# A graph network kernel: the first relational layer's products are made inside the node stage, four windows behind it

## The chip, the cores and the metric

The kernel runs on one core of a Trainium2 chip. The metric is the device time of one launch in microseconds (us), the median of several runs. Before the change it is 5022.82 us.

## What is computed

Two graph layers over 3125 nodes with 128 features and 100000 edges, each with a residual and a layer norm. Cut to what matters here:

```python
h = x @ W_lin + b_lin
msg = h[col] + (edge_attr @ W_edge + b_edge)
aggr = relu(segment_sum(msg, row, num_segments=N))
x1 = _layernorm(x + aggr)                      # the node stage makes this

def rgcn_conv(x, src, dst, etype, W, root, bias):      # three times, the first on x1
    seg = dst * r + etype
    h = (segment_sum(x[src], seg) / maximum(cnt, 1)).reshape(n, r, -1)
    return einsum('nrf,rfo->no', h, W) + x @ root + bias

out = _layernorm(x1 + rgcn_conv(relu(rgcn_conv(relu(rgcn_conv(x1, W1)), W2)), W3))
```

The kernel multiplies first and sums later: a relational layer begins with y = x W for all 8 edge types (W is 128 x 1024 then), and the edges gather rows of y.

## The kernel before

The nodes lie in 25 windows of 128 (NW = 25). The program runs once through these stages, each engine in the order in which its code is written, with semaphores between the engines:

1. sorting the edges, and summing edge data by window (`general` on TensorE, `take_chunk` on VectorE). This ends near 2545 us of the profile.
2. the node stage, window by window. For window w, `stage_sums` (ScalarE) copies the sums to `win_st`; `turn_sums` (TensorE) transposes them to a PSUM bank, in two transposes; `copy_turned_sums` (ScalarE, two copies) brings them back as `hT`; `node_sums` (TensorE) multiplies by W_lin and by the edge weights; `add_node_sums` (VectorE) adds x and takes the statistics; `root_of_window_var` (ScalarE) takes the square root; `norm_window` (VectorE) writes the normed window to `nodes` and counts `h_made`. `staggered` interleaves these functions: in step s it calls each with window s less its delay. For the steps in the middle it emits a hardware loop of four steps.
3. three relational layers. Each has a y stage, a message stage (`turn_picks`, `make_msgs`) and a summing stage (`relational`). In the y stage TensorE, per window, transposes the window of `nodes` or `h` (L1043), and multiplies it by 128 x 1024 weights as two matmuls of 512 columns into two PSUM banks (L806, the helper `whole`). ScalarE copies the transposed window to `kept_hT` (L641, the helper `copy`), and one of the two banks to `y_of`; VectorE copies the other (L1572). Two pairs of banks take turns, so the copies run beside the next window's matmuls. All 25 windows are written out in code.

A matmul of f32 data shows in the trace as two MATMUL rows, so the y of a window is four rows of 128x512, and `node_sums` is two of L1028 and two of L1029. A transpose is one row.

The lines of stage 2: L1021 and L1022 `turn_sums`, L1028 and L1029 `node_sums`, L731 the root, L1550 to L1556 `add_node_sums`, L1561 and L1564 `norm_window`. What ties the engines together there: `node_sums` of window w waits for `n_copied` of w (ScalarE) and for `n_taken` of w - 1, the first instruction of `add_node_sums` (VectorE).

Of the kernel before, what the change touches and what calls it, by code (L numbers as in the profile page):

```python
# [47 lines left out]
def gnn_resnorm(nc, x, src, dst, edge_attr, edge_type, W_lin, b_lin, W_edge, b_edge, W1, root1, b1,  # L48
# [62 lines left out]
    with ctx:  # L111
# [133 lines left out]
        at += SPH * BLK * R * 3  # L245
        w_sum = words(y_sb, at, SPH * BLK)
        at += SPH * BLK
        win_st = words(y_sb, at, 2 * SUM).rearrange("p (b f) -> p b f", b=2)
        at += 2 * SUM
        hT = words(y_sb, at, NB * P).rearrange("p (b m) -> p b m", b=NB)  # L250
        at += NB * P
        assert at <= pairs_at - 2 * NS, at


# [62 lines left out]
        a_sel = take(2 * BLK * P, F16).rearrange("p (b k m) -> p b k m", b=4, k=BLK)  # L317
        a_pick = take(2 * BLK * P).rearrange("p (b m) -> p b m", b=2)
        a_out = take(4 * BLK * D).rearrange("p (b f) -> p b f", b=4)
        at = late  # L320
        rows = take(RB * BLK * D).rearrange("p (b f) -> p b f", b=RB)
        b_sel = take(2 * BLK * P).rearrange("p (b k m) -> p b k m", b=2, k=BLK)
# [73 lines left out]
            for i in range(n // turns * turns, n):  # L396
                body(i, i % turns, i // turns)

        def staggered(eng, n, stages):

            last = n + max(delay for _, delay in stages)
            begin, end = -(-(last - n + NB) // NB) * NB, n // NB * NB
            assert begin <= end and all(delay >= -1 for _, delay in stages) and n % NB == 1

            def step(s):
                for body, delay in stages:
                    if 0 <= s - delay < n:
                        body(s - delay, (s - delay) % NB, (s - delay) // NB)

            for s in range(min(delay for _, delay in stages), begin):  # L410
                step(s)
            with eng.Fori(begin // NB, end // NB) as j:
                for b in range(NB):
                    for body, delay in stages:
                        body(NB * j + (b - delay), (b - delay) % NB, j + (b - delay) // NB)
            for s in range(end, last):
                step(s)
# [218 lines left out]
        def _(act):  # L636
# [94 lines left out]
                nc.scalar.activation(rstd[:, b:b + 1], mv[:, 2 * b + 1:2 * b + 2], ACT.Sqrt, bias=eps[:, 0:1]  # L731
                                     ).then_inc(S["sd_made"], 1)

            staggered(act, NW, ((copy_turned_sums, 0), (stage_sums, -1), (root_of_window_var, 1)))

            for l in range(3):
                for w in range(NW + 1):
                    if w < NW:
                        act.wait_ge(S["h_turned"], l * NW + w + 1)
                        copy(kept_hT[:, w * P:(w + 1) * P], ps[:, w % 2, 0:P], ACT.Relu if l else ACT.Copy  # L740
                             ).then_inc(S["h_copied"], 1)
                    if w:
                        act.wait_ge(S["y_made"], l * NW + w)
                        copy(y_of[:, 0:R // 2, w - 1, :], ps[:, 2 + 2 * ((w - 1) % 2), :].rearrange(
                            "p (r f) -> p r f", f=D)).then_inc(S["y_taken_act"], 1)

                def copy_pick(g, b, n):
                    par = b % 2
                    act.wait_ge(S["a_turned"], g + (l * AG + 1))
                    wait_used(act, S["a_made"], g + (l * AG - 1))  # L750
                    copy(a_pick[:, par, :], A_TRN[par]).then_inc(S["a_copied"], 1)

                def take_odd(g, b, n):
                    if b % 2:
                        act.wait_ge(S["a_made"], g + (l * AG + 1))
                        wait_used(act, stored[b], 16 * n + stored_before(l, b))
                        copy(a_out[:, b, :], ps[:, 2 + b, :]).then_inc(S["a_taken_act"], 1)

                in_turns_ahead(act, AG, copy_pick, take_odd, 4)
                if l == 0:  # L760
                    act.wait_ge(S["neg_made"], 1)
                for b in range(4):
                    act.wait_ge(stored[b], stored_before(l + 1, b))

                def square_of(s, b, n):
                    wait_used(act, S["b_picked_act"], s + (l * NS - 1))
                    copy(square[:, b % 2, :], iota[:, :], ACT.Square, bias=neg_lo[:, ds(s, 1)]
                         ).then_inc(S["b_squared"], 1)

                def pick_last(s, b, n):  # L770
                    act.wait_ge(S["b_squared"], s + (l * NS + 1))
                    wait_used(act, S["b_used"], s + (l * NS - 1))
                    copy(b_sel[:, b % 2, BLK - 1, :], square[:, b % 2, :], ACT.Relu, bias=slot_w[:, ds(s * BLK + (BLK - 1), 1)],
                         scale=neg_w[:, ds(s, 1)]).then_inc(S["b_picked_act"], 1)

                in_turns_led(act, NS, square_of, pick_last, RB, 1)
                if l < 2:
                    act.wait_ge(S["b_used"], NS * (l + 1))
                    for b in range(DVE_BANKS, ACC):
                        n = min(512, NW * D - 512 * b)  # L780
                        copy(h[:, 512 * b:512 * b + n], ps[:, b, 0:n]).then_inc(S["h_made_act"], 1)
# [6 lines left out]
        def _(pe):  # L788
# [241 lines left out]
                                 stop=True).then_inc(S["n_made"], 1)  # L1030

            pe.wait_ge(S["a_coded"], 1)
            staggered(pe, NW, ((turn_sums, 0), (node_sums, 0)))

            for l in range(3):
                if l:
                    pe.wait_ge(S["h_made_act"], (ACC - DVE_BANKS) * l)
                for w in range(NW + 1):
                    if w < NW:

                        pe.wait_ge(S["h_made"], w + 1 if l == 0 else NW + DVE_BANKS * l)
                        wait_used(pe, S["h_copied"], l * NW + w - 1)
                        nc.tensor.transpose(ps[:, w % 2, 0:P], (h if l else nodes)[:, w * D:(w + 1) * D], ident[:, :]  # L1043
                                            ).then_inc(S["h_turned"], 1)
                    if w:
                        pe.wait_ge(S["h_copied"], l * NW + w)
                        pe.wait_ge(S["y_taken_act"], l * NW + w)
                        pe.wait_ge(S["y_taken_dve"], l * NW + w)
                        for q in range(2):
                            m = whole(ps[:, 2 + 2 * ((w - 1) % 2) + q, :], kept_hT[:, (w - 1) * P:w * P],  # L1050
                                      w_rel[:, l, 512 * q:512 * (q + 1)])
                        m.then_inc(S["y_made"], 1)
# [48 lines left out]
        def _(dve):  # L1101
# [462 lines left out]
                v.tensor_scalar(at, at, mv[:, 2 * b:2 * b + 1], rstd[:, b:b + 1], ALU.subtract, ALU.mult  # L1564
                                ).then_inc(S["h_made"], 1)

            staggered(dve, NW, ((add_node_sums, 1), (norm_window, 1)))

            for l in range(3):
                for w in range(NW):  # L1570
                    dve.wait_ge(S["y_made"], l * NW + w + 1)
                    v.tensor_copy(y_of[:, R // 2:R, w, :], ps[:, 3 + 2 * (w % 2), :].rearrange("p (r f) -> p r f", f=D)  # L1572
                                  ).then_inc(S["y_taken_dve"], 1)

                def pick_slots(g, b, n):
                    par = b % 2
                    wait_used(dve, S["a_turned"], g + (l * AG - 3))
                    v.tensor_tensor(a_sel[:, b, :, :], iota1_h[:, :].unsqueeze(1).to_broadcast([P, BLK, P]),  # L1578
                                    a_code[:, ds(g * BLK, BLK)].unsqueeze(2).to_broadcast([P, BLK, P]), ALU.is_equal
                                    ).then_inc(S["a_picked"], 1)  # L1580

                def take_even(g, b, n):
                    if b % 2 == 0:
                        dve.wait_ge(S["a_made"], g + (l * AG + 1))
                        wait_used(dve, stored[b], 16 * n + stored_before(l, b))
                        v.tensor_copy(a_out[:, b, :], ps[:, 2 + b, :]).then_inc(S["a_taken_dve"], 1)  # L1586

                in_turns_led(dve, AG, pick_slots, take_even, 4, 3)
                for b in range(4):
                    dve.wait_ge(stored[b], stored_before(l + 1, b))  # L1590

                def weighted_one_hots(s, b, n):
                    wait_used(dve, S["b_used"], s + (l * NS - 1))
                    for k in range(BLK - 1):
                        m = v.tensor_scalar(b_sel[:, b % 2, k, :], iota[:, 0:P], slot_lo[:, ds(s * BLK + k, 1)],  # L1595
                                            slot_w[:, ds(s * BLK + k, 1)], ALU.is_equal, ALU.mult)
                    m.then_inc(S["b_picked"], 1)

                in_turns(dve, NS, weighted_one_hots, RB)
                dve.wait_ge(S["b_used"], NS * (l + 1))  # L1600
                if l < 2:
                    for b in range(DVE_BANKS):
                        v.tensor_copy(h[:, 512 * b:512 * (b + 1)], ps[:, b, :]).then_inc(S["h_made"], 1)
# [45 lines left out]
```

## Time and profile before

| what | value |
|---|---|
| median of 3 runs | 5022.82 us (5019.01 to 5030.74) |
| the profiled execution's own time | 5020.19 us |
| its span, from first to last instruction | 5018.4 us |
| busy: TensorE, VectorE, ScalarE, GpSimd | 80%, 67%, 43%, 49% of the span |
| mean granted TensorE clock | 0.904 of 2.4 GHz |
| node stage | 2545.5 to about 2600.5 us |
| first y stage | about 2600.5 to 2651 us |

Busy time is a union of the engine's instructions. The clock is 1.00 at 2.4 GHz and 0.50 at 1.2 GHz. Times in the rows are microseconds from the span's start. In a timeline row, the number in brackets is how long the engine was idle before the row, with what ended the wait.

### The profile page before, as it was taken

To read this page: it belongs to the slowest core of one execution; us is meant where nothing else is said; L and a number is where in the kernel's file an instruction comes from. 1 tells how busy PE (TensorE), PEld (TensorE's weight loads), DVE (VectorE), ACT (ScalarE), POOL (GpSimd) and SP (SyncE) were. 2 spreads that over 40 slices of the span, in tenths; PEclk is the share of its full clock that TensorE was granted. 3 is DMA by queue.
4 is the path that set the end of the run, shared out by engine and by line. 5 is a ranking of instruction groups with operands and counts; after the bars stand their busy time and mean duration, and the time that the engine had idled before them with its cause. 6 is when DMAs were issued, how large, how long until landed. Compare 5 with 4: busy or idle time off the path is not lost.

```text
span 5018.4 us, 118298 instructions
## 1 busy us (share of the span) xinstructions
PE 4026.0 (80%) x30835; PEld 3143.1 (63%) x30836; DVE 3343.5 (67%) x8053; ACT 2157.8 (43%) x5004; POOL 2442.9 (49%) x2369
## 2 busy tenths in 40 slices
PE   4588888888866665566678889999889999888997
PEld 2455555555545544445547777776777776777776
DVE  8847666666667777777745665665665765666667
ACT  0024444444421111111135555774555775555675
POOL 2877777777017777777710003770000773000575
PEclk9559888888988789988769999999999999999999
DMA  1111111111013233333214555773555773555676
GB/s 43 39 47 44 48 44 46 47 44 41 2 47 77 76 77 77 79 77 77 75 9 142 170 171 172 208 208 96 172 172 166 205 208 111 172 172 172 188 208 180
DMA packets 672518, 553.38 MB, mean 110 GB/s; under 512 B 158723, under 2 KB 584885, under 8 KB 672462
## 3 DMA queue, kind: packets, MB, share of 16 engines
q0 software_dynamic: 111712, 277.47, 19.6%
q1 hardware_dynamic: 560750, 275.24, 18.9%
q8 instruction: 26, 0.43, 0.0%
q14 instruction: 30, 0.25, 0.0%
HBM read 307.55 MB, written 244.94 MB: 110 GB/s over the span
## 4 chain that ended last, share of the span: by engine, by line
PE 55%; POOL 15%; issue 14%; DVE 10%; DMA 4%; DVEq 1%; ACT 0%; POOLq 0%; SPq 0%; ACTq 0%
PE ps L806 25%; PE ps L803 23%; POOL y_sb L617 13%; DMA mid<-msgs,block_idx 4%; PE ps L1062 4%; POOL mid L629 2%; DVE mid L1419 2%; DVE y_sb L1229 1%; DVE mid L1393 1%; PE ps L901 1%; DVE mid L1229 1%; DVE mid L1383 1%; DMA y_sb<-in_x_dram,idx_st 0%; DVE y_sb L1259 0%; PE ps L1028 0%
## 5 line engine op out<-in xcount | busy, mean ns | idle before, releaser
L803 PE MATMUL ps<-mid 128*128 128x128 f32 (+3 forms) x8452 | 1493.2, 311 | 251.6 <-DVE mid L1419 160.0
L641 ACT ACTIVATE mid<-ps 128x512 f32<-128x512 f16 (+4 forms) x2484 | 1085.0, 464 | 1204.1 <-PE ps L803 496.7
L629 POOL DMA_INDIRECT mid<-msgs,block_idx x750 | 716.5, 955 | 1746.3 <-DMA msgs<-mid 1499.5
L803 PEld LDWEIGHTS ps<-mid 128*128 128x128 f32 (+3 forms) x8452 | 911.6, 168 | 524.8 <-issue 278.4
L806 PE MATMUL ps<-y_sb,mid 128*128 x6552 | 945.8, 287 | 133.4 <-issue 130.2
L606 POOL DMA_INDIRECT slot_rows<-y_sb,row_st x784 | 916.1, 1169 | 269.4 <-issue 229.5
L617 POOL DMA_INDIRECT y_sb<-in_x_dram,idx_st x808 | 792.6, 981 | 475.2 <-issue 249.9
L806 PEld LDWEIGHTS ps<-y_sb,mid 128*128 128x128 f32 x6552 | 793.9, 191 | 259.1 <-issue 213.8
L1595 DVE TENSOR_SCALAR mid<-iota,slot_lo,slot_w 128x128 f32<-128x128 f32 x2250 | 666.5, 378 | 312.1 <-PE ps L803 301.9
L806 PE MATMUL ps<-y_sb 128*128 128x193 f32 x1616 | 413.1, 409 | 293.0 <-DVE mid L1521 188.2
L641 ACT ACTIVATE y_sb<-ps 128x512 bf16<-128x512 f16 (+2 forms) x375 | 205.1, 554 | 1002.3 <-PE ps L983 873.0
L1586 DVE COPY mid<-ps 128x512 f32<-128x512 f32 x411 | 284.9, 693 | 482.6 <-PE ps L806 482.6
L806 PEld LDWEIGHTS ps<-mid 100*128 100x128 f32 (+2 forms) x1884 | 369.7, 216 | 301.7 <-ACT mid L641 108.7
L806 PEld LDWEIGHTS ps<-y_sb 128*128 128x128 f32 x1616 | 335.1, 236 | 314.9 <-DVE mid L1521 238.8
L1578 DVE TENSOR_TENSOR mid<-iota_h,a_code 128x512 f16<-128x512 f16 x819 | 525.5, 683 | 0.0
L803 PE MATMUL ps<-y_sb 128*100 128x50 f16 (+2 forms) x3886 | 494.9, 250 | 12.5 <-DVE y_sb L1229 12.5
L806 PE MATMUL ps<-mid 100*128 100x50 f32 (+2 forms) x1884 | 446.9, 331 | 59.0 <-DVEq L1300 48.6
L641 ACT ACTIVATE mid<-zeros,slot_w 128x128 f32<-128x128 f32 x750 | 371.2, 495 | 206.7 <-PE ps L803 172.1
L1521 DVE TENSOR_TENSOR mid<-mid,ps 128x193 f32 x808 | 286.3, 354 | 196.8 <-PE ps L806 67.6
L1419 DVE TENSOR_SCALAR mid<-iota_h,mid 128x1000 bf16<-128x1000 f16 x784 | 384.1, 551 | 0.8 <-PE ps L803 0.8
L641 ACT ACTIVATE zeros<-iota,zeros 128x128 f32<-128x128 f32 x750 | 300.8, 401 | 106.1 <-DMA msgs<-mid 11.4
L1383 DVE TENSOR_TENSOR mid<-ps,y_sb 128x204 f32<-128x204 f32 x196 | 72.3, 369 | 378.3 <-PE ps L806 378.3
(243 smaller groups left out, 3504.5 us busy)
## 6 DMA issues: line engine op xcount, KB each, us to landing
msgs<-mid SPq DMA_DIRECT2D x819, 256.0 KB, 2.3
y_sb<-slot_rows SPq DMA_DIRECT2D x101, 268.0 KB
y_sb<-in_edge_attr_dram SPq DMA_DIRECT2D x54, 256.0 KB
y_sb<-in_x_dram,idx_st POOLq DMA_INDIRECT x808, 2.5
slot_rows<-y_sb,row_st POOLq DMA_INDIRECT x784
mid<-msgs,block_idx POOLq DMA_INDIRECT x750, 3.7
y_sb<-in_edge_attr_dram SPq DMA_DIRECT2D x44, 224.0 KB
mid<-in_L_gnn_W_dram SPq DMA_DIRECT2D x3, 512.0 KB
```

The lines of the kernel that those rows point to most:

```text
L606: nc.gpsimd.indirect_dma_start(out=slot_rows, out_offset=bass.IndirectOffsetOnAxis(ap=row_st[:, b, k:k + 1], axis=0), in_=stage[:, b, PAY ...
L617: nc.gpsimd.indirect_dma_start(out=slots[b][:, k, 0:D], out_offset=None, in_=x, in_offset=bass.IndirectOffsetOnAxis(ap=idx_st[:, b, k:k + ...
L629: nc.gpsimd.indirect_dma_start(out=rows[:, s % RB, :], out_offset=None, in_=msg_blocks, in_offset=bass.IndirectOffsetOnAxis(ap=block_idx[: ...
L641: return nc.scalar.activation(o, i, func, **kw)
L803: return nc.tensor.matmul(o, a, b, start=False, stop=False, skip_group_check=True)
L806: return nc.tensor.matmul(o, a, b, start=True, stop=True, skip_group_check=True)
L1062: t = nc.tensor.transpose(A_TRN[par][:, P * k:P * (k + 1)], a_sel[:, b, k, :], ident_h[:, :])
L1419: v.tensor_scalar(pick_hi[:, i, :], iota_h[:, 0:HI], hi_f[:, par, 4 * b + i:4 * b + i + 1], mult[:, ds(c, 1)], ALU.is_equal, ALU.mult).the ...
L1521: v.tensor_tensor(to, to, ps[:, (k // 2) % 2, SUM * (k % 2):SUM * (k % 2 + 1)], ALU.add).then_inc(S["tile_added"], 1)
L1578: v.tensor_tensor(a_sel[:, b, :, :], iota1_h[:, :].unsqueeze(1).to_broadcast([P, BLK, P]), a_code[:, ds(g * BLK, BLK)].unsqueeze(2).to_bro ...
L1586: v.tensor_copy(a_out[:, b, :], ps[:, 2 + b, :]).then_inc(S["a_taken_dve"], 1)
L1595: m = v.tensor_scalar(b_sel[:, b % 2, k, :], iota[:, 0:P], slot_lo[:, ds(s * BLK + k, 1)], slot_w[:, ds(s * BLK + k, 1)], ALU.is_equal, AL ...
```

## The change

The first layer's y is no longer a stage of its own. `staggered` gets new members: on TensorE `turn_nodes`, three windows behind, and `make_y`, four behind; on ScalarE `keep_turned` (three behind) and `take_y` (four behind); on VectorE `take_y` (four behind). The node stage so has 29 steps, of which 21 (steps 4 to 24) do both a window of nodes and a window of y. TensorE's steps are all written out (`rolled=False`); the copies of the first layer on ScalarE and VectorE, which were written out, stand in the hardware loop of four steps for the middle steps (8 to 23). The buffers `win_st` and `hT` move out of `y_sb`, which is now written meanwhile, into `mid`. Layers 2 and 3 stay as they were.

```diff
@@ -314,6 +314,10 @@
         at = late
+        win_st = take(2 * SUM).rearrange("p (b f) -> p b f", b=2)
+        hT = take(NB * P).rearrange("p (b m) -> p b m", b=NB)
+        assert at <= late + 2 * BLK * P
+        at = late
@@ -396,7 +396,7 @@
-        def staggered(eng, n, stages):
+        def staggered(eng, n, stages, rolled=True):
@@ -407,8 +407,10 @@
-            for s in range(min(delay for _, delay in stages), begin):
+            for s in range(min(delay for _, delay in stages), begin if rolled else last):
                 step(s)
+            if not rolled:
+                return
@@ -731,14 +733,23 @@
+            def keep_turned(w, b, n):
+                act.wait_ge(S["h_turned"], w + 1)
+                copy(kept_hT[:, ds(w * P, P)], ps[:, b % 2, 0:P]).then_inc(S["h_copied"], 1)
+
+            def take_y(w, b, n):
+                act.wait_ge(S["y_made"], w + 1)
+                copy(y_of[:, 0:R // 2, ds(w, 1), :].squeeze(2), ps[:, 2 + 2 * (b % 2), :].rearrange(
+                    "p (r f) -> p r f", f=D)).then_inc(S["y_taken_act"], 1)
+
-            staggered(act, NW, ((copy_turned_sums, 0), (stage_sums, -1), (root_of_window_var, 1)))
+            staggered(act, NW, ((copy_turned_sums, 0), (stage_sums, -1), (root_of_window_var, 1), (keep_turned, 3),
+                                (take_y, 4)))
@@ -1030,17 +1041,32 @@
-            staggered(pe, NW, ((turn_sums, 0), (node_sums, 0)))
+            def turn_nodes(w, b, n):
+                pe.wait_ge(S["h_made"], w + 1)
+                wait_used(pe, S["h_copied"], w - 1)
+                nc.tensor.transpose(ps[:, b % 2, 0:P], nodes[:, w * D:(w + 1) * D], ident[:, :]
+                                    ).then_inc(S["h_turned"], 1)
+
+            def make_y(w, b, n):
+                pe.wait_ge(S["h_copied"], w + 1)
+                pe.wait_ge(S["y_taken_act"], w + 1)
+                pe.wait_ge(S["y_taken_dve"], w + 1)
+                for q in range(2):
+                    m = whole(ps[:, 2 + 2 * (b % 2) + q, :], kept_hT[:, w * P:(w + 1) * P],
+                              w_rel[:, 0, 512 * q:512 * (q + 1)])
+                m.then_inc(S["y_made"], 1)
+
+            staggered(pe, NW, ((turn_sums, 0), (node_sums, 0), (turn_nodes, 3), (make_y, 4)), rolled=False)
@@ -1564,10 +1590,16 @@
+            def take_y(w, b, n):
+                dve.wait_ge(S["y_made"], w + 1)
+                v.tensor_copy(y_of[:, R // 2:R, ds(w, 1), :].squeeze(2),
+                              ps[:, 3 + 2 * (b % 2), :].rearrange("p (r f) -> p r f", f=D)
+                              ).then_inc(S["y_taken_dve"], 1)
 
-            staggered(dve, NW, ((add_node_sums, 1), (norm_window, 1)))
+            staggered(dve, NW, ((add_node_sums, 1), (norm_window, 1), (take_y, 4)))
```

In each engine's part, the loop over windows of a relational layer then runs only for layers 2 and 3 (`range(NW + 1 if l else 0)`).

TensorE's order before, at the end of the node stage, where its last window is followed by the first windows of y (the names are those of the buffers; in brackets the semaphores waited for):

```order
L1021 MATMUL ps<-ident,y_sb 128x128 [waits n_staged]
L1022 MATMUL ps<-ident,y_sb 65x128
L1028 MATMUL ps<-w_lin,y_sb 128x128 [waits n_taken,n_copied]
L1029 MATMUL ps<-w_ea,y_sb 128x128
L1043 MATMUL ps<-ident,mid 128x128 [waits h_made] x2
L806 MATMUL ps<-mid 128x512 [waits y_taken_dve,y_taken_act,h_copied]
L806 MATMUL ps<-mid 128x512
```

TensorE's order in the changed kernel, one whole step of the middle and the start of the next (L1032 and L1033 are `turn_sums`, L1039 and L1040 `node_sums`, L1047 `turn_nodes`, L817 `make_y`):

```order
L1032 MATMUL ps<-ident,mid 128x128 [waits n_staged]
L1033 MATMUL ps<-ident,mid 65x128
L1039 MATMUL ps<-w_lin,mid 128x128 [waits n_taken,n_copied]
L1040 MATMUL ps<-w_ea,mid 128x128
L1047 MATMUL ps<-ident,mid 128x128 [waits h_copied,h_made]
L817 MATMUL ps<-mid 128x512 [waits y_taken_dve,y_taken_act,h_copied]
L817 MATMUL ps<-mid 128x512
L1032 MATMUL ps<-ident,mid 128x128 [waits n_staged]
L1033 MATMUL ps<-ident,mid 65x128
L1039 MATMUL ps<-w_lin,mid 128x128 [waits n_taken,n_copied]
```

The matmuls of y now stand between one window's node sums and the next window's.

ScalarE's order before, one step of the node stage ahead of its loop (L641 with 128x128 and 65x128 is `copy_turned_sums`, with 128x193 `stage_sums`):

```order
L641 ACTIVATE y_sb<-ps 128x128 [waits n_made,n_turned]
L641 ACTIVATE y_sb<-ps 65x128
L641 ACTIVATE y_sb<-mid 128x193 [waits n_turned]
L731 ACTIVATE rstd<-mv,eps 128x1 [waits bn_step]
L641 ACTIVATE y_sb<-ps 128x128 [waits n_made,n_turned]
```

ScalarE's order in the changed kernel, one step at the same place:

```order
L643 ACTIVATE mid<-ps 128x128 [waits n_made,n_turned]
L643 ACTIVATE mid<-ps 65x128
L643 ACTIVATE mid<-mid 128x193 [waits n_turned]
L733 ACTIVATE rstd<-mv,eps 128x1 [waits bn_step]
L643 ACTIVATE mid<-ps 128x128 [waits h_turned]
L643 ACTIVATE y_sb<-ps 128x4x128 [waits y_made]
L643 ACTIVATE mid<-ps 128x128 [waits n_made,n_turned]
```

The copy of y, which waits for `y_made`, now stands directly ahead of the next window's `copy_turned_sums`.

## Rows read from the trace of the kernel before

**Rows 1.** The page, part 4: the chain that ended last, by engine.

```profile
PE 55%; POOL 15%; issue 14%; DVE 10%; DMA 4%; DVEq 1%; ACT 0%; POOLq 0%; SPq 0%; ACTq 0%
```

**Rows 2.** Busy time by stretch: node stage, first y stage (the header names the columns).

```profile
core 0: us, PE busy (x) PEld busy (x) DVE busy (x) ACT busy (x) POOL busy (x), PEclk, DMA share, GB/s
2545.50:2600.50 55.00, 40.94 (x149) 31.04 (x150) 30.17 (x120) 25.16 (x99) 0.00 (x0) 0.50 0.00 0
2600.50:2651.00 50.50, 48.90 (x128) 21.62 (x126) 18.51 (x31) 19.21 (x51) 0.00 (x0) 0.93 0.00 1
```

**Rows 3.** Timeline of TensorE, two late steps of the node stage.

```profile
2595.97 0.63 PE L1029 MATMUL ps<-w_ea,y_sb 65*128 65x128 f32 x2
...
2597.56 0.79 PE L1028 MATMUL ps<-w_lin,y_sb 128*128 128x128 f32 x2 [0.53 <-ACT y_sb L641]
2598.14 0.63 PE L1029 MATMUL ps<-w_ea,y_sb 65*128 65x128 f32 x2
2598.57 0.42 PE L1021 MATMUL ps<-ident,y_sb 128*128 128x128 f32 x1
...
2599.73 0.79 PE L1028 MATMUL ps<-w_lin,y_sb 128*128 128x128 f32 x2 [0.53 <-ACT y_sb L641]
```

**Rows 4.** Timeline of ScalarE in the same steps.

```profile
2597.86 0.29 ACT L731 ACTIVATE rstd<-mv,eps 128x1 f32<-128x1 f32 x1
2599.24 0.44 ACT L641 ACTIVATE y_sb<-ps 128x128 f32<-128x128 f32 x2 [1.09 <-PE ps L1022]
```

**Rows 5.** Timeline of VectorE in the same steps; the last row is outside the loop.

```profile
2596.76 0.29 DVE L1550 SCALAR_TENSOR_TENSOR mid<-ps,mid 128x128 f32 x1 [0.20 <-PE ps L1029]
...
2597.64 0.18 DVE L1556 BATCH_NORM_AGGREGATE mv<-stats 128x2 f32<-128x6 f32 x1
2598.19 0.16 DVE L1561 RECIPROCAL rstd<-rstd 128x1 f32<-128x1 f32 x1 [0.36 <-ACT rstd L731]
2598.39 0.35 DVE L1564 TENSOR_SCALAR mid<-mid,mv,rstd  x1
2598.82 0.29 DVE L1550 SCALAR_TENSOR_TENSOR mid<-ps,mid 128x128 f32<-128x128 f32 x1
```

**Rows 6.** Timeline of TensorE: node sums of window 4; first two windows of y.

```profile
2555.95 0.79 PE L1028 MATMUL ps<-w_lin,y_sb 128*128 128x128 f32 x2 [0.53 <-ACT y_sb L641]
...
2602.60 3.78 PE L806 MATMUL ps<-mid 128*128 128x512 f32 x4 [1.22 <-ACT mid L641]
...
2606.38 2.25 PE L806 MATMUL ps<-mid 128*128 128x512 f32 x4
```

**Rows 7.** Timeline of TensorE, ScalarE and VectorE, late in the y stage.

```profile
2645.18 1.88 PE L806 MATMUL ps<-mid 128*128 128x512 f32 x4
2646.91 0.27 PE L1043 MATMUL ps<-ident,mid 128*128 128x128 f32 x1
...
2645.27 0.60 ACT L641 ACTIVATE y_sb<-ps 128x512 f32<-128x512 f32 x1 [1.06 <-PE ps L806]
2645.77 0.27 ACT L641 ACTIVATE mid<-ps 128x128 f32<-128x128 f32 x1
...
2647.11 0.69 DVE L1572 COPY y_sb<-ps 128x512 f32<-128x512 f32 x1 [1.14 <-PE ps L806]
...
2650.65 0.69 DVE L1572 COPY y_sb<-ps 128x512 f32<-128x512 f32 x1 [1.03 <-PE ps L806]
```

**Rows 8.** Timeline of VectorE in the message stage: what follows a copy.

```profile
2654.45 0.69 DVE L1586 COPY mid<-ps 128x512 f32<-128x512 f32 x1 [0.70 <-PE ps L806]
2655.06 0.68 DVE L1578 TENSOR_TENSOR mid<-iota_h,a_code 128x512 f16<-128x512 f16 x1
```

**Rows 9.** Busy time by stretch, elsewhere, in the columns of rows 2.

```profile
260.00:290.00 30.00, 30.00 (x64) 15.89 (x64) 19.08 (x63) 2.52 (x9) 22.68 (x25) 0.50 0.19 54
...
2000.00:2015.00 15.00, 8.29 (x73) 6.55 (x69) 10.91 (x32) 2.69 (x7) 11.34 (x13) 1.00 0.34 88
...
2150.00:2170.00 20.00, 12.68 (x86) 10.44 (x86) 14.68 (x43) 3.19 (x7) 15.35 (x16) 0.83 0.32 80
```

More of the change, by code:

```diff
@@ L247, in gnn_resnorm @@
         at += SPH * BLK
[L248 to L251, printed above, removed]
         assert at <= pairs_at - 2 * NS, at
@@ L732, in root_of_window_var @@
                                      ).then_inc(S["sd_made"], 1)
-            staggered(act, NW, ((copy_turned_sums, 0), (stage_sums, -1), (root_of_window_var, 1)))
+            def keep_turned(w, b, n):
[7 more added lines that the diff above has]
+                                (take_y, 4)))
             for l in range(3):
-                for w in range(NW + 1):
+                for w in range(NW + 1 if l else 0):
                     if w < NW:
                         act.wait_ge(S["h_turned"], l * NW + w + 1)
-                        copy(kept_hT[:, w * P:(w + 1) * P], ps[:, w % 2, 0:P], ACT.Relu if l else ACT.Copy
-                             ).then_inc(S["h_copied"], 1)
+                        copy(kept_hT[:, w * P:(w + 1) * P], ps[:, w % 2, 0:P], ACT.Relu).then_inc(S["h_copied"], 1)
                     if w:
@@ L1037, in _ @@
                     pe.wait_ge(S["h_made_act"], (ACC - DVE_BANKS) * l)
-                for w in range(NW + 1):
+                for w in range(NW + 1 if l else 0):
                     if w < NW:
-                        pe.wait_ge(S["h_made"], w + 1 if l == 0 else NW + DVE_BANKS * l)
+                        pe.wait_ge(S["h_made"], NW + DVE_BANKS * l)
                         wait_used(pe, S["h_copied"], l * NW + w - 1)
-                        nc.tensor.transpose(ps[:, w % 2, 0:P], (h if l else nodes)[:, w * D:(w + 1) * D], ident[:, :]
+                        nc.tensor.transpose(ps[:, w % 2, 0:P], h[:, w * D:(w + 1) * D], ident[:, :]
                                             ).then_inc(S["h_turned"], 1)
@@ L1565, in norm_window @@
                                 ).then_inc(S["h_made"], 1)
-            staggered(dve, NW, ((add_node_sums, 1), (norm_window, 1)))
+            def take_y(w, b, n):
[4 more added lines that the diff above has]
+            staggered(dve, NW, ((add_node_sums, 1), (norm_window, 1), (take_y, 4)))
             for l in range(3):
-                for w in range(NW):
+                for w in range(NW if l else 0):
                     dve.wait_ge(S["y_made"], l * NW + w + 1)
```

## The prediction

> **What bounds the kernel now.** I first read the chain that ended last: TensorE holds 55% of it [rows 1], so the kernel is a sequence of stages most of which end by TensorE. What the change can move is read from its two stages. By stretches [rows 2], the node stage lasts 55.0 us at a granted clock of 0.50 with TensorE busy 40.9 us, and the first y stage 50.5 us at 0.93 with TensorE busy 48.9 us. GpSimd and the DMA queues do nothing in either, so only three engines are to be watched. The node stage is a loop of waits at the low clock; the y stage is TensorE's own work, nearly all at the high one.
>
> In a step of the node stage, TensorE starts the node sums at 2597.56 and again at 2599.73, a period of 2.17 us [rows 3]. In it the four node sums take 1.01 us (to 2598.57), the two transposes of the next window follow, ScalarE starts its two copies at 2599.24 and needs 0.44 us [rows 4], and 0.05 us later TensorE goes on. TensorE waits 0.53 us in a period. From the node sums of window 4 at 2555.95 [rows 6] to those of window 24 at 2599.73 are 20 periods, 43.8 us.
>
> In the y stage, a window begins at 2645.18 and its matmuls end at 2646.91: 1.73 us, and with the transpose that stands between two windows 1.83 us [rows 7]. The copies of y start 0.19 us after TensorE goes on (2647.11 against 2646.91) and are hidden: 0.69 us on VectorE, 0.60 us on ScalarE, against 1.83. At the low clock the first window took 3.78 us [rows 6]; the second took 2.25 us where later ones take 1.88, so the clock rose in it, some 4.3 us after dense work began at 2602.60. From the last window's node sums at 2599.73 to the start of the last copy at 2650.65 are 50.9 us. The stretch that the change touches is then 43.8 + 50.9 = **94.7 us**.
>
> **The change, part by part.** No arithmetic goes away: TensorE still has 25 windows of y at 1.83 us. What can be won is the waiting of the node stage, and the low clock in it. But the new code lets y lie under the waits only in part, and this is the point of the forecast. In a step TensorE does node sums, then the transpose, then y, then the next window's `turn_sums`; the next node sums wait for ScalarE's `copy_turned_sums`, and this now stands behind ScalarE's copy of y, which waits for the end of that y. So each step has a round trip that nothing covers but the two transposes of `turn_sums`.
>
> One step at the high clock:
> - node sums: 1.01 us at the low clock, of which 0.16 is the first load of weights. The matmuls halve: 0.43, and about 0.09 for the load: 0.52.
> - transpose and y of a window: 1.83.
> - end of y to the start of its copy: 0.19.
> - ScalarE: the next instruction starts 0.50 us after the copy of y does (2645.77 against 2645.27) [rows 7]; the two copies of the sums 0.44; to TensorE 0.05. Sum 0.99.
> - VectorE has a path of the same kind, since the node sums also wait for `n_taken`: the copy of y, then the first instruction of `add_node_sums`. A copy lets its successor start after 0.61 us [rows 8]; the addition is 0.29 [rows 5], and 0.05: 0.95, just shorter.
> - together 0.52 + 1.83 + 0.19 + 0.99 = 3.53 us.
>
> In the hardware loop the copy of y has an address and a wait value out of registers. The price of such a wait shows in `add_node_sums`: in the loop it starts at 2596.76, 0.16 us after the node sums' end (2595.97 + 0.63), outside it at 2598.82, 0.05 us after 2598.14 + 0.63 [rows 3, 5]. So 0.11 us is added in the 16 looped steps: 3.64 us. The 20 periods from window 4 to window 24 cost 16 x 3.64 + 4 x 3.53 = 72.4 us.
>
> Other work in the step has room. After the start of the copies, VectorE needs 0.61 + 0.11 to reach `add_node_sums`; the aggregate starts 0.88 us after that (2597.64 against 2596.76) and ScalarE's root follows 0.22 us later, at 1.8; then `keep_turned` 0.27 us ends near 2.4; `norm_window` ends near 2.7 (its reciprocal 0.33 us after the root's start, its end 0.55 us after that) [rows 4, 5, 7]. All lie inside 3.5 us. The delays of three and four windows mean that `turn_nodes` and `make_y` find what they wait for done in the step before. If a later root delayed `keep_turned`, then `take_y` behind it on ScalarE would be late next, and that takes a delay of about 1 us.
>
> The start: steps 0 to 3 stay waits at the low clock. Step 3 adds one transpose, 0.21 us. Step 4 is dense. At the low clock a step is 1.01 + 3.63 (its transpose and y, 2606.38 less 2602.60 without the first load) + 0.25 + 0.99 = 5.88 us. Its dense run on TensorE, up to the next `turn_sums`, is 5.1 us. Before, the clock rose some 4.3 us into such work. If it rises so here, half of 4.3 is lost, 2.1; if it misses that step, half of 5.1 + 4.3, 4.7. I take 3.0.
>
> The tail: from the node sums of window 24 to the last copy are 0.52, four windows with transpose (7.32), one without (1.73), and 0.19: 9.8 us, at the high clock.
>
> Moving `win_st` and `hT` and writing out TensorE's loop cost nothing: same shapes, and register work on TensorE goes away, where it was under waits. If the written-out code had to be fetched late it would show as idle time of issue; the y stage, written out too, shows none.
>
> Sum: 0.2 + 72.4 + 3.0 + 9.8 = **85.4 us**, against 94.7: a gain of **9.3 us**. The message stage starts right after the last copies and waits for nothing else, so this reaches the end. The profiled execution took 5020.19 us, which gives 5010.9; it lies 2.6 us below the median of the runs shown, so the median should be about **5013.5 us**.
>
> Bounds of this case: without the loop's 0.11 and with the clock up at once, 0.2 + 70.6 + 2.1 + 9.8 = 82.7, a gain of 12. With VectorE's copy not overlapped (0.69 + 0.11 + 0.29 + 0.05 = 1.14 us), 0.25 for the drain and the late clock, a period is 3.74 and the sum 0.2 + 74.8 + 4.7 + 9.8 = 89.5, a gain of 5.
>
> **The rivals.**
>
> (A) *The clock does not hold; slower.* All of the forecast rests on periods at the high clock: at the low one a step costs 5.88 us, more than the 2.17 + 1.83 = 4.0 that it replaces. TensorE idles about 0.9 us in each step of 3.6. If half of the steps ran low, 20 x 4.76 + 0.2 + 9.8 = 105 us, 10 us slower; if all did, 0.2 + 117.6 + 19.3 = 137, 42 us slower (5065). It decides from about four low steps beyond those counted (9.3 / 2.3). For it: 260 to 290 us runs at 0.50 with TensorE busy all the time, and 2150 to 2170 at 0.83 with it busy 63% [rows 9], so the clock does fall and stay low under load here. Against it: at 2000 to 2015 it was granted 1.00 with TensorE busy 55% [rows 9]; and these same y matmuls raised it within two windows [rows 6] and kept it. In the new step TensorE is busy about 2.75 of 3.6 us. Chance 0.09.
>
> The Trainium skill (TensorE: Matmul & The Clock Gate, A second HAM failure mode: psum-queue depth-cycling) tells of a kernel that cycled through PSUM banks and idled shortly between groups of matmuls, so that its clock went up and down and it lost throughput by it. The new step has that shape. By that rule the sum would be nearer 105 us than 85; the rows above lean against it for gaps this short, and only the changed kernel's trace can settle it.
>
> (B) *The round trip is longer than the rows say; no change.* Nowhere in this trace does one wait go from TensorE over a copy and a second copy back to TensorE. With a period of 4.0 us, 0.2 + 80 + 3 + 9.8 = 93, a gain of 2. It speaks for it that two engines must both finish, and against it that each part was read from a row. Chance 0.08.
>
> (C) *The gain is lost behind*, because the message stage waits for something not moved. The rows show only copies of y ahead of it. Chance 0.02, and then no change.
>
> **How the numbers follow.** The forecast has a chance of 0.81, with its own range of gains 5 to 12 us. A measurement of this kernel can tell about 0.2% from no change, 10 us. My 9.3 lies just inside that, so the forecast splits: 0.36 faster by over 0.2%, 0.45 within it. (B) and (C) add 0.10 to "within"; (A) gives 0.08 slower and 0.01 within it (few low steps). To this I add 0.02 to slower, taken from "within", for the runs' own spread. The range takes in gains up to 12 and the spread of single runs (5019 to 5031), and on the slow side (B) and the mild end of (A): 5006 to 5023.
>
> **What would show it.** In the trace of the changed kernel: node sums at a steady period of 3.5 to 3.75 us from window 5 or 6 on, at a granted clock of 1.00; TensorE idle 0.7 to 1.0 us ahead of each, ended by ScalarE's copy or VectorE's addition; the copy of y starting 0.2 to 0.3 us after y ends; the last copy of y near 2641 us. Wrong would be: a clock between 0.50 and 0.95 over 2565 to 2640 (A); a period above 3.9 at 1.00, and what stands in it (B); the last copy early and the span the same (C).

## The result: 8.5 us faster, 0.17%

The changed kernel has a median of 5015.08 us (5004.78 to 5022.70, 20 runs), the kernel before 5023.19 us (5012.18 to 5030.74, 20 runs). The ratio of their runs is 0.9983, with a 95% interval of 0.9976 to 0.9990: 8.5 us less, between 5 and 12. The forecast was a gain of 9.3 us and a median of 5013.5.

The profiled execution took 5017.71 us (span 5016.0), only 2.5 us less than that of before. This is not the size of the change: stage 1, which the change does not touch, took longer in this execution. Its end, the first `turn_sums`, is at 2550.75 here and was at 2545.50 before; over the ten profiles of this study it lies between 2542.3 and 2550.8. So I measure the change by the stretch from the first `turn_sums` to the start of the last copy of the first y. It was 105.15 us (2545.50 to 2650.65 [rows 7]) and is 97.05 (2550.75 to 2647.80): **8.1 us less**. What lies behind it took 2367.8 us before and 2368.2 after.

The stretches of the changed kernel, in the columns of rows 2 (busy time and number of instructions on TensorE, its weight loads, VectorE, ScalarE, GpSimd; then the granted clock):

```profile
2545.50:2556.00 10.50, 4.26 (x18) 2.98 (x18) 5.64 (x20) 3.37 (x10) 0.00 (x0) 0.50 0.00 0
...
2565.00:2640.00 75.00, 55.32 (x224) 30.53 (x223) 37.94 (x120) 34.00 (x119) 0.00 (x0) 1.00 0.00 1
```

From 2565 to 2640 the clock is 1.00 throughout, with TensorE busy 74% of the time. Its timeline where the steps become dense (start, duration, and in brackets the idle time before and what ended it):

```profile
2559.61 0.63 PE L1040 MATMUL ps<-w_ea,mid 65*128 65x128 f32 x2
2560.03 0.42 PE L1047 MATMUL ps<-ident,mid 128*128 128x128 f32 x1
...
2561.41 0.80 PE L1039 MATMUL ps<-w_lin,mid 128*128 128x128 f32 x2 [0.53 <-ACT mid L643]
...
2562.64 3.00 PE L817 MATMUL ps<-mid 128*128 128x512 f32 x4
2565.48 0.27 PE L1032 MATMUL ps<-ident,mid 128*128 128x128 f32 x1
...
2566.71 0.46 PE L1039 MATMUL ps<-w_lin,mid 128*128 128x128 f32 x2 [0.86 <-ACT mid L643]
```

The first y takes 3.00 us, where it took 3.78 before [rows 6] and 1.88 later on: the clock rises in it. The period (from one window's node sums to the next's) is 5.30 us from 2561.41 on, then 3.59 (2566.71 to 2570.30). One step in the hardware loop, all engines:

```profile
2594.97 0.27 PE L1032 MATMUL ps<-ident,mid 128*128 128x128 f32 x1
...
2595.27 0.60 ACT L643 ACTIVATE y_sb<-ps 128x512 f32 x1 [1.43 <-PE ps L817]
2595.30 0.69 DVE L1595 COPY y_sb<-ps 128x512 f32 x1 [1.16 <-PE ps L817]
2595.76 0.43 ACT L643 ACTIVATE mid<-ps 128x128 f32<-128x128 f32 x2
2595.91 0.28 DVE L1576 SCALAR_TENSOR_TENSOR mid<-ps,mid 128x128 f32 x1
...
2596.34 0.46 PE L1039 MATMUL ps<-w_lin,mid 128*128 128x128 f32 x2 [0.99 <-DVE mid L1576]
2596.64 0.39 PE L1040 MATMUL ps<-w_ea,mid 65*128 65x128 f32 x2
...
2596.97 1.88 PE L817 MATMUL ps<-mid 128*128 128x512 f32 x4
...
2598.69 0.27 PE L1032 MATMUL ps<-ident,mid 128*128 128x128 f32 x1
```

This is the round trip of the forecast. y ends where the next `turn_sums` begins (2594.97). ScalarE's copy starts 0.30 us later, its two copies of the sums end at 2596.19. VectorE's copy starts at 2595.30, its addition 0.61 later, and ends at 2596.19, too. TensorE goes on at 2596.34, 1.37 us after the end of y, of which the transposes cover little. The period is 3.70 to 3.73 us in the loop, and 3.84 to 3.87 in the three steps where the loop jumps back; these three lie above the 3.5 to 3.75 that the forecast named. The last copy of y is at 2647.80 and not near 2641, mostly because the node stage began 5.25 us later in this execution.

### The profile page after: what moved, and what is told of

The parts are those of the page before. It is cut to its first block, busy times and chain, and to the rows that moved or that the text cites. A ratio compares the mean times of both kernels' runs of the same rounds, so it can differ in the third digit from the quotient of the medians.

```text
span 5016.0 us, 118331 instructions
## 1 busy us (share of the span) xinstructions
PE 4038.6 (81%) x30835; PEld 3155.7 (63%) x30836; DVE 3354.4 (67%) x8053; ACT 2159.9 (43%) x5004; POOL 2452.6 (49%) x2369
## 4 chain that ended last, share of the span: by engine, by line
PE 52%; POOL 20%; issue 15%; DVE 8%; DMA 4%; DVEq 1%; ACT 0%; POOLq 0%; ACTq 0%; SPq 0%
PE ps L817 25%; PE ps L814 21%; POOL y_sb L619 11%; POOL slot_rows L608 6%; PE ps L1088 4%; DMA mid<-msgs,block_idx 3%; POOL mid L631 2%; DVE mid L1445 1%; DVE y_sb L1255 1%; DMA y_sb<-in_x_dram,idx_st 1%; DVE mid L1419 1%; PE ps L912 1%; DVE y_sb L1285 0%; DVE mid L1255 0%; PE ps L1107 0%
## 5 line engine op out<-in xcount | busy, mean ns | idle before, releaser
L643 ACT ACTIVATE mid<-ps 100x50 f32<-100x50 f32 (+5 forms) x2534 | 1095.8, 460 | 1173.7 <-PE ps L814 456.4
L608 POOL DMA_INDIRECT slot_rows<-y_sb,row_st x784 | 932.0, 1189 | 265.5 <-issue 236.6
L817 PE MATMUL ps<-y_sb,mid 128*128 x6552 | 946.0, 287 | 133.1 <-issue 128.8
L817 PEld LDWEIGHTS ps<-y_sb,mid 128*128 128x128 f32 x6552 | 794.1, 191 | 258.2 <-issue 207.3
L1627 DVE TENSOR_SCALAR mid<-iota,slot_lo,slot_w 128x128 f32<-128x128 f32 x2250 | 676.9, 381 | 302.5 <-PE ps L814 289.5
L817 PE MATMUL ps<-y_sb 128*128 128x193 f32 x1616 | 435.8, 423 | 264.8 <-DVE mid L1547 188.9
L643 ACT ACTIVATE y_sb<-ps 128x512 bf16<-128x512 f16 (+2 forms) x325 | 194.1, 597 | 980.4 <-PE ps L994 839.7
L817 PEld LDWEIGHTS ps<-mid 100*128 100x128 f32 (+2 forms) x1884 | 362.5, 213 | 308.0 <-ACT mid L643 127.0
L817 PEld LDWEIGHTS ps<-y_sb 128*128 128x128 f32 x1616 | 354.5, 249 | 286.5 <-DVE mid L1547 227.9
L814 PE MATMUL ps<-y_sb 128*100 128x50 f16 (+2 forms) x3886 | 507.7, 254 | 12.0 <-DVE y_sb L1255 11.9
L817 PE MATMUL ps<-mid 100*128 100x50 f32 (+2 forms) x1884 | 445.6, 329 | 71.9 <-DVEq L1326 48.8
```

Source lines behind the costliest of these rows:

```text
L608: nc.gpsimd.indirect_dma_start(out=slot_rows, out_offset=bass.IndirectOffsetOnAxis(ap=row_st[:, b, k:k + 1], axis=0), in_=stage[:, b, PAY ...
L643: return nc.scalar.activation(o, i, func, **kw)
L814: return nc.tensor.matmul(o, a, b, start=False, stop=False, skip_group_check=True)
L817: return nc.tensor.matmul(o, a, b, start=True, stop=True, skip_group_check=True)
```

## The experiments

All intervals are 95%, and all ratios are against runs of the kernel before on the same chip. The medians of those runs are 5021 to 5023 us. Since single runs of one kernel differ by 12 to 30 us, the periods and the stretch are read from each profile, and each is one execution.

| kernel | median, us | ratio to before | period in the middle | stretch |
|---|---|---|---|---|
| before | | 1 | 2.17 (nodes), 1.83 (y) | 105.15 |
| changed | 5015.08 | 0.9983 (0.9976 to 0.9990) | 3.71 | 97.05 |
| copies of y later | 5008.87 | 0.9971 (0.9959 to 0.9983) | 3.29 | 88.96 |
| `turn_sums` earlier | 5016.17 | 0.9999 (0.9978 to 1.002) | 3.93 | 101.94 |
| both | 4993.63 | 0.9941 (0.9920 to 0.9963) | 2.49 | 72.35 |
| both, all written out | 4991.17 | 0.9941 (0.9927 to 0.9954) | 2.49 | 72.70 |
| before, wait filled | 5013.63 | 0.9985 (0.9973 to 0.9997) | 1.88 to 2.26 (nodes) | 101.30 |
| VectorE's copy later | 5011.31, one run | | 3.64 | 94.97 |
| ScalarE's copy later | 5014.16, one run | | 3.71 | 98.18 |
| changed, all written out | 5008.92, one run | | 3.59 | 95.10 |

**1. The copies of y one window later.** The step's copies on ScalarE and VectorE then take a y that is long made.

```diff
-            staggered(act, NW, (..., (keep_turned, 3), (take_y, 4)))
+            staggered(act, NW, (..., (keep_turned, 3), (take_y, 5)))
-            staggered(dve, NW, ((add_node_sums, 1), (norm_window, 1), (take_y, 4)))
+            staggered(dve, NW, ((add_node_sums, 1), (norm_window, 1), (take_y, 5)))
```

Expected: 

> The changed kernel with both copies of y one window later (delay 5, so a step's copies take the y that the step before made). My theory: the period of 3.71 us in the loop is y, the wait for its copies, the copies, then the two copies of the sums. With the copies of y out of that round trip, what is left is the transposes of turn_sums behind y (0.21, and 0.2 to land), 0.44 for ScalarE's copies, 0.05: a period of about 3.2 us, 20 x 0.5 = 9 to 10 us faster than the changed kernel, 17 us faster than the kernel before. Rival: the period is set by something else in the step (VectorE's statistics, the drain of y), and it stays at 3.6 to 3.7.

Measured: 0.9971 (9 to 21 us less than before), and in the trace a period of 3.29 us where I expected 3.2. The stretch is 16.2 us shorter than before and 8.1 shorter than in the changed kernel, though the clock rose later here (first dense period 5.81 us). With a delay of 5 `staggered` loops only the steps 12 to 23; TensorE's period is 3.29 on both sides of step 12, so this does not bear on it. TensorE's wait is now the one named, behind `turn_sums` (timeline of this kernel):

```profile
2590.85 0.27 PE L1032 MATMUL ps<-ident,mid 128*128 128x128 f32 x1
...
2591.27 0.43 ACT L643 ACTIVATE mid<-ps 128x128 f32<-128x128 f32 x2 [0.79 <-PE ps L1033]
...
2591.76 0.49 PE L1039 MATMUL ps<-w_lin,mid 128*128 128x128 f32 x2 [0.53 <-ACT mid L643]
```

From the end of y (2590.85) to the node sums are 0.91 us instead of 1.37. So the copies of y do set the period of the changed kernel; the rival (something else in the step) falls.

**2. `turn_sums` ahead of y, the copies as they were.**

```diff
-            staggered(pe, NW, ((turn_sums, 0), (node_sums, 0), (turn_nodes, 3), (make_y, 4)), rolled=False)
+            staggered(pe, NW, ((node_sums, 0), (turn_sums, -1), (turn_nodes, 3), (make_y, 4)), rolled=False)
```

Expected: 

> The changed kernel with turn_sums of the next window ahead of the step's transposes and y on TensorE; the copies of y stay where they are. My theory: the two transposes lay under the wait, so taking them out of it wins nothing, or costs their 0.21 us, since they now stand in the dense part: period 3.7 to 3.9 us in the loop, 0 to 4 us slower than the changed kernel, 4 to 8 us faster than the kernel before. Rival: the transposes and their landing are on the round trip, and the period falls to 3.3 us or less.

Measured: a period of 3.93 us in the loop, 0.22 more than in the changed kernel, which is the two transposes; the stretch is 4.9 us longer than in the changed kernel and 3.2 shorter than before, each about 1 us past the worse end of what I expected. Of the 4.9, 0.6 lie in the first dense period (5.88 us against 5.30), where the clock rose later. The ratio 0.9999 (0.9978 to 1.002) would not tell by itself; one of the 12 runs took 5069.40 us at a mean granted clock of 0.786, a run that was not traced. The transposes lay under the wait.

**3. Both edits.**

Expected: 

> Both edits at once: the copies of y a window later, and turn_sums ahead of y. My theory: no wait of TensorE is left between y and the next node sums, so the period falls to TensorE's own work (0.43 + 0.21 + 1.83 = 2.5 us) or to VectorE's 2.6 us (0.61 for the copy of y, 1.98 from the addition to the end of the norm): 20 x 1.1 = 22 us faster than the changed kernel, 30 us (0.6%) faster than the kernel before. Rival: a wait that I have not seen takes its place, and the period stays over 3 us.

Measured: 0.9941, 30 us less than before (19 to 40), with a stretch of 72.35 us. The stretch by itself explains 33. TensorE has no wait left (timeline, then busy time by stretch):

```profile
2597.12 0.38 PE L1039 MATMUL ps<-w_lin,mid 128*128 128x128 f32 x2
...
2597.89 1.88 PE L817 MATMUL ps<-mid 128*128 128x512 f32 x4
2599.62 0.38 PE L1039 MATMUL ps<-w_lin,mid 128*128 128x128 f32 x2
```

```profile
2565.00:2609.00 44.00, 44.00 (x195) 26.88 (x194) 31.48 (x106) 27.90 (x106) 0.00 (x0) 1.00 0.00 1
```

The node sums (0.45 us from 2597.12 to 2597.57), three transposes (0.32, to 2597.89) and y (1.73) fill the 2.50 us. VectorE has hardly more room: in this execution its copies of y start at 2595.33, 2597.80 and 2600.28, 2.47 us apart, so its chain of copy, addition, statistics and norm is within 0.02 us of TensorE's own work. Against the changed kernel, the first edit alone wins 8 us of the stretch and the second alone loses 5; together they win 25. The next node sums wait for two things behind the end of y: the copies, and the transposes with what hangs on them. Each edit takes out one.

**4. The kernel before, its wait filled.** Two matmuls per step that nothing reads, behind `turn_sums`:

```diff
                 nc.tensor.transpose(ps[0:EA1, 6, P:2 * P], win_st[:, b % 2, D:SUM], ident[:, :]
                                     ).then_inc(S["n_turned"], 1)
+                for q in range(2):
+                    whole(ps[:, 4, 0:384], ident_h[:, :], iota_h[:, 0:384])
```

Expected: 

> The kernel before with two more matmuls of 384 columns in each step of the node stage, into a PSUM bank that nothing reads, which fill TensorE's wait; the results are the same. It separates the clock from the overlap. If the low clock was what the node stage paid for, the filled stage runs at a granted clock of 1.00 with a period of about 1.4 to 1.5 us instead of 2.17: 25 x 0.7 = 15 to 19 us faster than the kernel before, more than the change itself brought. If the clock does not rise, the time stays within 2 us of the kernel before; if the added matmuls are on the path, it is up to 10 us slower.

Measured: the clock did rise, but the stretch fell by only 3.9 us, a quarter of what I expected; the ratio of 0.9985 (1.5 to 14 us less) holds that. The busy time by stretch of this kernel, and TensorE's timeline in its node stage:

```profile
2552.00:2576.00 24.00, 14.76 (x96) 10.29 (x96) 13.93 (x58) 12.63 (x49) 0.00 (x0) 0.99 0.00 0
2576.00:2580.00 4.00, 3.94 (x16) 2.94 (x16) 2.53 (x11) 1.51 (x7) 0.00 (x0) 0.57 0.00 0
2580.00:2600.00 20.00, 12.05 (x79) 8.42 (x78) 12.27 (x51) 9.09 (x39) 0.00 (x0) 1.00 0.00 1
```

```profile
2586.06 0.46 PE L1030 MATMUL ps<-w_lin,y_sb 128*128 128x128 f32 x2 [0.65 <-DVE mid L1552]
...
2587.93 0.46 PE L1030 MATMUL ps<-w_lin,y_sb 128*128 128x128 f32 x2 [0.65 <-DVE mid L1552]
```

At the high clock the period is 1.88 us, not 1.4, and TensorE now waits for VectorE. One window's addition, statistics, reciprocal and norm form a chain, which took 1.98 us in the kernel before (2596.76 to 2598.74 [rows 5]). I had left it out. So the low clock cost the node stage 0.2 to 0.3 us a window and not 0.7. The high clock did not hold throughout: it was 0.50 for 3.4 us from 2576.2 on, after steps in which TensorE had waited 0.65 to 1.03 us of 1.88 to 2.26, and again from 2600.1 to 2606.9, at the start of y. From the first `turn_sums` to the last node sums the filled kernel is 4.8 us shorter than before; from there to the last copy of y it is 0.9 longer. The clock in the node stage alone is worth about 4 us of the stretch.

**5 and 6. One of the two copies later.** Each is one of the two lines of experiment 1.

Expected, VectorE's: 

> VectorE alone takes its half of y one window later; ScalarE stays as in the changed kernel. In the changed kernel both ways from the end of y to the next node sums (ScalarE: copy of y, two copies of the sums; VectorE: copy of y, addition) end within 0.05 us of each other. My theory: freeing one leaves the other, so the period in the loop stays 3.65 to 3.71 us; only the steps where the loop jumps back, 3.87 us where VectorE comes late, fall to the same, 0.5 to 1 us in all. Rival: VectorE alone holds the round trip, and the period falls by 0.2 us or more. Read from the trace, since the time cannot tell 1 us.

Expected, ScalarE's: 

> The mirror: ScalarE alone takes its half of y one window later, VectorE stays. My theory: the period stays 3.6 to 3.7 us in the loop and about 3.85 at its jumps, with TensorE's waits now ended by VectorE's addition. Rival: ScalarE alone holds the round trip, and the period falls to 3.3 us.

Measured, with VectorE's later: 3.64 us in the loop, 3.55 ahead of it (3.59 in the changed kernel), and the jumps no longer show; the 20 periods are 2.0 us shorter (0.2 of it in the first, where the clock rises), where I expected 0.5 to 1. With ScalarE's later: 3.71, jumps 3.84 to 3.87, as in the changed kernel. TensorE's timeline, first the one with VectorE's copy later, then the other:

```profile
2598.47 0.49 PE L1039 MATMUL ps<-w_lin,mid 128*128 128x128 f32 x2 [0.88 <-ACT mid L643]
...
2602.12 0.49 PE L1039 MATMUL ps<-w_lin,mid 128*128 128x128 f32 x2 [0.88 <-ACT mid L643]
```

```profile
2596.62 0.46 PE L1039 MATMUL ps<-w_lin,mid 128*128 128x128 f32 x2 [0.98 <-DVE mid L1576]
...
2600.33 0.46 PE L1039 MATMUL ps<-w_lin,mid 128*128 128x128 f32 x2 [0.97 <-DVE mid L1576]
```

Two paths of nearly one length: VectorE's is the longer, by 0.07 us in the loop and 0.04 ahead of it, and ScalarE's takes over at once. Freed one by one they win 0.07 or nothing, together 0.42 (experiment 1).

**7. The changed kernel, all engines written out** (`rolled=False` on ScalarE and VectorE too).

Expected: 

> The changed kernel with ScalarE's and VectorE's steps written out, too, instead of looped. Theory: the looped copy of y waits on a value out of a register, which costs 0.11 us in each looped step, and the jumps cost 0.15 more: the period becomes 3.59 us throughout, 2.5 us less in the 20 periods. Rival: the 0.11 us comes from something else in the middle steps, and stays.

Measured: 3.59 us in every step, looped or not before; the stretch is 2.0 us shorter, though the clock rose later in this execution (first dense period 5.92 us against 5.30). So the loop costs 0.12 us a step and 0.15 more at a jump.

**8. Both edits, all written out.**

Expected: 

> The fastest form that the runs point to: copies of y a window later, turn_sums ahead of y, and all three engines written out. With the kernel that has the first two (period 2.47 us, 2.6 at the loop's jumps) TensorE's own work already fills the step, so writing out wins 0.5 to 1 us only: 30 us (0.6%) faster than the kernel before. Rival: the written-out code of three engines comes late from memory and the period grows.

Measured: 0.9941 (0.9927 to 0.9954), period 2.49, the same as with the loops, where one period of 2.60 was all that a jump cost; the 0.5 to 1 us that I expected does not show. The stretch is 0.35 us longer than in experiment 3, with a first dense period of 4.76 us against 4.35, so this form cannot be told from that one. The period did not grow, so the rival falls.

## Why the prediction was right, step by step

**The mechanism.** The *"round trip that nothing covers but the two transposes"* stands: experiment 1 shortened it by taking the copies out, experiment 2 showed that the transposes lay in its cover, and the two together took it away. Of the two paths, which I put at 0.99 us for ScalarE and 0.95 for VectorE, I had the wrong one as the longer. In the step shown above, VectorE's addition starts 0.61 us after its copy, lasts 0.28, and TensorE goes on 0.15 after its end: 1.04 us. I had taken 0.05 for this last part, which the rows show for ScalarE only (2599.24 + 0.44 to 2599.73 [rows 3, 4]) and which holds for ScalarE again in experiment 1 (2591.27 + 0.43 to 2591.76). So in all 20 dense steps from 2566.71 on TensorE waits for VectorE, whose addition ends 0.15 us before the node sums, while ScalarE's copies end 0.11 us or more before them; the row at 2566.71 names ScalarE, but its copies had ended 0.11 us earlier and were not what came last.

**The terms**, forecast and measured from the node sums of window 4 on (2561.41) to the last copy (2647.80):

- 20 periods without the clock's part: 72.4 forecast, 74.3 measured (2561.41 to 2637.47, 76.1, less 1.7). Outside the loop 3.59 against 3.53, in it 3.71 against 3.64. The excess is VectorE's handing over, 0.15 us and not 0.05; with VectorE's copy out of the path, experiment 5 shows 3.55 and 3.64, what I had summed for ScalarE's path. The jumps of the loop, three times 0.15, I had left out.
- the clock's late rise: 3.0 taken, 1.7 measured (the first dense period of 5.30 less 3.59). This term is in part luck: in experiments 6 and 7, whose first dense step does the same work, the clock rose later and that period was 5.92 us (a loss of 2.3), against my 5.88 for a whole step at the low clock.
- the tail: 9.8 forecast, 10.3 measured. TensorE lost 0.46 us once (y at 2642.22, where it would have followed at 2641.76), of which 0.30 show as idle, because `keep_turned` stood on ScalarE behind a root that came late:

```profile
2641.65 0.27 PE L1047 MATMUL ps<-ident,mid 128*128 128x128 f32 x1
2642.22 1.99 PE L817 MATMUL ps<-mid 128*128 128x512 f32 x4 [0.30 <-ACT mid L643]
```

```profile
2641.71 0.29 ACT L733 ACTIVATE rstd<-mv,eps 128x1 f32<-128x1 f32 x1 [1.09 <-DVE mv L1582]
2641.91 0.26 ACT L643 ACTIVATE mid<-ps 128x128 f32<-128x128 f32 x1
```

The forecast had named this order as the one that would be late next, and found about 1 us of room; that holds in the dense steps but not in the tail, where a step lasts 1.83 us.

- step 3's transpose: 0.2 forecast, 0.2 measured.

The sum is 86.6 against 85.4. The three misses (+1.9, -1.3, +0.5) leave 1.1 us, and with rounding 1.2; that the second offsets much of the first is luck. The gain in the stretch is 8.1 us against 9.3.

**Rival (A), the clock does not hold**, did not come. The granted clock was 1.00 over 2565 to 2640 with TensorE idle 0.85 to 1.14 us in every 3.6 to 3.9. The Trainium skill (TensorE: Matmul & The Clock Gate, A second HAM failure mode: psum-queue depth-cycling) tells of a kernel that went through PSUM banks and lost throughput as its clock went up and down with the short waits between: the changed kernel's trace shows no such fall in these 75 us. That is no rule for waits of about this length, since in experiment 4 the clock did fall for 3.4 us among waits of 0.65 to 1.03. The price I had put on a low step was right (5.92 us), so that about four of them would have taken the gain.

**Rival (B), a longer round trip**, came in a small part: 0.06 to 0.07 us a step, and 0.15 more at three jumps. **Rival (C)** did not come: the rest behind the stretch took 2367.8 us before and 2368.2 after.

**Where the gain comes from.** In the text above I said that what can be won is the waiting and the low clock. Experiment 4 sizes the second at about 4 us when the clock is raised alone. Experiment 3 shows what the first could have given: where the node stage of before had a wait of 0.53 us in each step, the changed kernel put a new one of 0.85 to 1.14 us. The gain of 8 us is what was left; 25 us more of the stretch lay in where `take_y` and `turn_sums` stand.

## What to carry to other kernels

When a piece of work is slid under another stage's waits, look at what stands behind it in each queue: here its copy stood directly ahead of the copy that the next step begins with, and the new round trip took 25 of the 33 us that the stretch could give. Consume a result one step later than it is made, and issue the next step's first link ahead of the long piece; do both, since each alone left the other chain in place. And when an engine waits for two others, compare the lengths of both paths before freeing one, with the handing over read from a row of each engine.

## What I had not expected of the hardware

- From the end of the last instruction that it waits for, TensorE's node sums start 0.15 us later when that is VectorE's addition and 0.05 us later when it is ScalarE's copy. The kernel before shows both (VectorE's addition from 2551.19 to 2551.48 and node sums at 2551.63; for ScalarE those of rows 3), and nothing in the experiments departs from it.
- At the high clock the node stage was no faster than 1.88 us a window: VectorE's chain of small dependent instructions bound it (experiment 4). A loop jump on VectorE cost up to 0.37 us there (2.25 against 1.88).
- A copy of 512 columns lets the next instruction start before it ends: after 0.61 of 0.69 us on VectorE, after 0.49 of 0.60 on ScalarE in the step shown above, as in rows 7 and 8.
- The end of stage 1 varies by 8 us between the ten profiled executions (2542.3 to 2550.8), as much as this change is worth. A single profile's span says nothing about a change of this size; the stretch that it touches does.
